# Values held as weights on column halves, the attention result turned back, and its mixing moved ahead of the feed-forward

### What does this kernel compute?

```python
x = _L0_xattn_ref(ctx_1024, x, trans_W, trans_b)     # alignment, 64 x 256 x 256
q, k, v = x, ctx_1024, ctx_1024
for i in range(3):
    # one layer, 4 heads of 64 columns
    Q, K, V = relu(q @ Wq[i] + bq[i]), relu(k @ Wk[i] + bk[i]), relu(v @ Wv[i] + bv[i])
    scores = einsum('hbqd,hbkd->hbqk', Qh, Kh) / sqrt(64)
    scores = where(key_mask == 0.0, NEG, scores)     # a key row whose sum is 0 is masked
    attn = softmax(scores) * query_mask
    out = einsum('hbqk,hbkd->hbqd', attn, Vh)        # the "mixing"
    enc = layer_norm(out + q, gamma[i], beta[i])
    enc = leaky_relu(enc @ Wff[i] + bff[i], 0.2) + enc
    q = k = v = enc
```

### What was edited?

The values become the weights, 64 columns of one head at a time. The turned probabilities stream, 256 columns in one go, and heads 0 and 1 (then 2 and 3) write partitions 0 to 63 and 64 to 127 of one bank. The result comes out turned, so ScalarE copies it to SBUF (`mix_out`), TensorE turns it back with four transposes (`back_0`, `back_1`), and VectorE scales it and adds the residual (`blend_0`, `blend_1`). The sums of the probabilities come out of the exponentials (`accum_out`), with a small correction for masked keys (`none_exp`, `weights`), in place of the column of ones. The mixing moves ahead of the feed-forward, whose two halves now write two banks, 7 and 6. `norm` moves behind the turning of the probabilities, and `values_out` ahead of it; the first step's special places in the list (k == 0, k == 4) go.

```diff
-                step("norm", feed)
-                step("norm_out", feed)
...
+                step("weights", attend)
                 step("turn_0", attend)
                 step("turn_1", attend)
                 step("turn_2", attend)
                 step("turn_3", attend)
+                step("norm", feed)
+                step("norm_out", feed)
                 step("norm_parts", feed)
                 step("keys", project)
                 step("row", project)
...
+                step("mix", attend)
+                step("mix_out", attend)
+                step("back_0", attend)
+                step("blend_0", attend)
                 step("align_turned", closing)
...
-                step("feed", feed)
+                step("feed_0", feed)
+                step("back_1", attend)
+                step("blend_1", attend)
+                if feed is not None:
+                    step("row_taken", project)
+                step("feed_1", feed)
                 step("feed_out", feed)
...
-                step("mix", attend)
...
+                for m in range(DT):
+                    for b, (t, n) in enumerate(blocks):
+                        for j in (m, m + 2):
+                            h = HEAD_OF_SLOT[j]
...
+                            rows = slice(DH * (h % 2), DH * (h % 2) + DH)
+                            mm = pe.matmul(ps[rows, BANK_MIX + m, 0:S], v[u.c][0:n, b, h, :], prob_t[0:n, j, b, :],
+                                           start=b == 0, stop=b == len(blocks) - 1)
+                    mm.then_inc(av_mm, 1)
+
+            def back(u, m):
+                pe.wait_ge(att_rd, u.n * DT + (m + 1))
                 for s in range(ST):
-                    for j in range(HEADS):
-                        h = HEAD_OF_SLOT[j]
...
-                        for b, (t, n) in enumerate(blocks):
-                            mm = pe.matmul(ps[:, BANK_MIX + s, h * VH:(h + 1) * VH], prob_t[0:n, j, b, s * P:(s + 1) * P],
-                                           v[u.c][0:n, b, h, :], start=b == 0, stop=b == len(blocks) - 1)
-                    mm.then_inc(av_mm, 1)
+                    mm = pe.transpose(ps[:, BANK_MIX + m, s * P:(s + 1) * P], att_t[:, m, s * P:(s + 1) * P], ident[:])
+                mm.then_inc(back_mm, 1)
...
                     act.activation(prob[:, s, j, 0:n], bank2(2 * s + j // 2)[:, j % 2, 0:n], ACT.Exp,
-                                   bias=nmax[:, s, j:j + 1]).then_inc(p_rd, 1)
+                                   bias=nmax[:, s, j:j + 1], accum_out=p_sum[:, s, j:j + 1]).then_inc(p_rd, 1)
+                if s == ST - 1:
+                    act.activation(none_exp[:], nmax[:], ACT.Exp).then_inc(nexp_rd, 1)
...
+            def mix_out(u):
+                for m in range(DT):
+                    act.wait_ge(av_mm, u.n * DT + (m + 1))
+                    act.wait_ge(back_mm, u.n * DT)
+                    act.activation(att_t[:, m, :], ps[:, BANK_MIX + m, 0:S], ACT.Copy).then_inc(att_rd, 1)
+
             def feed_out(u):
-                act.wait_ge(ff_mm, u.n + 1)
                 act.wait_ge(enc_rd, u.n * DT)
                 for m in range(DT):
-                    act.activation(ff[:, m, :], bank2(BANK_FF)[:, m, :], ACT.Identity, bias=col(COL_BFF, u.l, m)).then_inc(u_rd, 1)
+                    act.wait_ge(ff_mm, u.n * DT + (m + 1))
+                    act.activation(ff[:, m, :], bank2(BANK_FF[m])[:, m, :], ACT.Identity, bias=col(COL_BFF, u.l, m)).then_inc(u_rd, 1)
...
+            def weights(u):
...
+                dve.scalar_tensor_tensor(p_kept[:], none_exp[:], masked[:], p_sum[:], ALU.mult, ALU.add).then_inc(kept_rd, 1)
+                dve.wait_ge(kept_rd, u.n + 1)
+                dve.reciprocal(rsum[:], p_kept[:]).then_inc(rsum_rd, 1)
...
+            def blend(u, m):
+                dve.wait_ge(rscale_rd, u.n + 1)
+                dve.wait_ge(back_mm, u.n * DT + (m + 1))
                 for s in range(ST):
-
-                    recip = ps[:, BANK_MIX + s, HEADS * VH:HEADS * VH + HEADS]
-                    dve.wait_ge(av_mm, u.n * ST + (s + 1))
-                    dve.reciprocal(recip, mixed(s)[:, :, DH]).then_inc(rsum_rd, 1)
...
+                    for j in (m, m + 2):
+                        h = HEAD_OF_SLOT[j]
+                        at = s * P + DH * (h % 2)
+                        ins = dve.scalar_tensor_tensor(res[:, s, h * DH:(h + 1) * DH], ps[:, BANK_MIX + m, at:at + DH], rscale[:, s, j:j + 1],
                                                        enc_n[u.c][:, s, h * DH:(h + 1) * DH], ALU.mult, ALU.add)
```

More of the change, by code:

```diff
@@ L51, in build_program @@
     CTX_PAD = T_CTX + T_CTX % 2
-    VH = DH + 1
     assert D == 2 * P and S == 2 * P and DH == 64 and ALONE == 1 and T_CTX < P and ROUNDS > 3
@@ L100, in build_program @@
         kt = sb3("kt", [P, DT, S])
-        v = sb3("v", [P, ST, HEADS, VH])
+        v = sb3("v", [P, ST, HEADS, DH])
         xt_hi = sb("xt_hi", [P, DT, S], F32R)
@@ L120, in build_program @@
         none_keep = sb("none_keep", [P, 1])
+        some_keep = sb("some_keep", [P, 1])
+        masked = sb("masked", [P, 1])
         keep_v = sb("keep_v", [P, ST])
@@ L127, in build_program @@
         prob_t = sb("prob_t", [P, HEADS, ST, S])
+        p_sum = sb("p_sum", [P, ST, HEADS])
+        none_exp = sb("none_exp", [P, ST, HEADS])
+        p_kept = sb("p_kept", [P, ST, HEADS])
+        rsum = sb("rsum", [P, ST, HEADS])
         rscale = sb("rscale", [P, ST, HEADS])
+        att_t = sb("att_t", [P, DT, S])
         res = sb("res", [P, ST, D])
@@ L157, in build_program @@
         BANK_V, BANK_ROW = 6, 6
-        BANK_ZT, BANK_FF, BANK_AL_TURN = 7, 7, 7
+        BANK_ZT, BANK_AL_TURN = 7, 7
+        BANK_FF = (7, 6)
         BANK_AL_X = 0
@@ L184, in build_program @@
         nat_rd, keepq_rd, keepbf_rd, q_rd, kraw_rd, row_rd = (sem(s) for s in ("nat_rd", "keepq_rd", "keepbf_rd", "q_rd", "kraw_rd", "row_rd"))
-        kt_rd, none_rd, keepv_rd, vcol_rd, v_rd = (sem(s) for s in ("kt_rd", "none_rd", "keepv_rd", "vcol_rd", "v_rd"))
+        kt_rd, none_rd, keepv_rd, some_rd, v_rd = (sem(s) for s in ("kt_rd", "none_rd", "keepv_rd", "some_rd", "v_rd"))
         max_rd, p_rd, ptd_rd, pta_rd = (sem(s) for s in ("max_rd", "p_rd", "ptd_rd", "pta_rd"))
-        rsum_rd, rscale_rd, res_rd = (sem(s) for s in ("rsum_rd", "rscale_rd", "res_rd"))
+        masked_rd, nexp_rd, kept_rd, rsum_rd, rscale_rd = (sem(s) for s in ("masked_rd", "nexp_rd", "kept_rd", "rsum_rd", "rscale_rd"))
+        att_rd, back_mm, res_rd = (sem(s) for s in ("att_rd", "back_mm", "res_rd"))
         bn_rd, mv_rd, var_rd, std_rd, stde_rd, rstd_rd, z_rd = (
@@ L218, in projected_with, with fed_with @@
             return u.it * PER_ROUND + (u.c + 2 - PER_ROUND)
+        def fed_with(u):
+            if isinstance(u.it, int) and u.it == ROUNDS:
+                return u.n + 1
+            return u.n + 2
         def in_first_round(u):
@@ L283, in period @@
                     step("spread", feed)
-                    if k == 4:
-                        step("values_1", attend)
                     step("scores_1", attend)
                     step("exps_0", attend)
-                    if k != 4:
-                        step("values_1", attend)
+                    step("values_1", attend)
                     step("maxes_1", attend)
@@ L294, in period @@
                     step("natural_out", project)
+                    step("values_out", attend)
+                step("align_low", closing)
                 step("align_taken", opened_at(k - 1))
                 step("queries", project)
-                step("norm", feed)
-                step("norm_out", feed)
                 step("align_rest", closing)
-                if k == 0:
-                    step("align_split", opening)
                 step("keep", project)
[L303 to L306, removed]
+                step("weights", attend)
                 step("turn_0", attend)
@@ L317, in period @@
                 step("align_turn_out", closing)
-                if k > 0:
-                    step("queries_out", project)
+                step("queries_out", project)
                 step("keys_out", project)
                 step("row_out", project)
-                if k > 0:
-                    step("align_split", opening)
+                step("align_split", opening)
                 if closing is not None:
@@ L328, in period @@
                     step("align_add", closing)
+                step("mix", attend)
+                step("mix_out", attend)
+                step("back_0", attend)
+                step("blend_0", attend)
                 step("align_turned", closing)
-                if k == 0:
-                    step("align_scores", opening)
-                    step("align_probs", opening)
-                step("feed", feed)
+                step("feed_0", feed)
[4 more added lines that the diff above has]
+                step("feed_1", feed)
                 step("feed_out", feed)
-                if k > 0:
```

(114 more changed lines are left out.)

### Where does the old version spend its time?

How to read it: one execution, slowest core, us unless ns; L and a number is a source line. 1 busy time by engine, 2 the same in 40 slices (tenths; PEclk the granted TensorE clock), 3 DMA queues, 4 the chain that set the end, 5 groups by cost and what they waited for, 6 DMA issues and landing times.

```text
span 2943.0 us, 73005 instructions
## 1 busy us (share of the span) xinstructions
PE 2842.8 (97%) x23552; PEld 2635.4 (90%) x23552; DVE 2189.5 (74%) x8029; ACT 1912.8 (65%) x5889; POOL 1094.4 (37%) x1540
## 2 busy tenths in 40 slices
PE   7999999999999999999999999999999999999985
PEld 6999999999999999999999999999999999999874
DVE  6777777777777777777777777777777777777763
ACT  4666666666666666666666666666666666666652
POOL 3343434343333434343343434343333334343321
PEclk9999999999999999999999999999999999999986
DMA  2000000000010000000010100000000101000000
GB/s 90 2 29 6 26 9 22 18 13 24 7 30 1 30 5 26 15 16 24 7 30 1 30 5 26 12 19 18 13 24 7 30 2 29 5 26 15 5 12 4
DMA packets 62461, 52.39 MB, mean 18 GB/s; under 512 B 20450, under 2 KB 62114, under 8 KB 62116
## 3 DMA queue, kind: packets, MB, share of 16 engines
q1 hardware_dynamic: 62116, 47.69, 5.4%
HBM read 30.89 MB, written 16.78 MB: 16 GB/s over the span
## 4 chain that ended last, share of the span: by engine, by line
PE 83%; DVE 13%; issue 3%; ACT 1%; DMA 0%; POOL 0%; SPq 0%; DVEq 0%; POOLq 0%; ACTq 0%
PE ps L614 17%; PE ps L432 13%; PE ps L433 11%; PE ps L434 11%; PE ps L598 9%; PE ps L579 9%; PE ps L624 4%; DVE res L937 3%; DVE nmax L904 2%; PE ps L504 2%; PE ps L516 2%; PE ps L536 2%; PE ps L456 2%; DVE bn L914 2%; PE ps L563 1%
## 5 line engine op out<-in xcount | busy, mean ns | idle before, releaser
L732 ACT ACTIVATE prob<-ps,nmax 128x256 f32<-128x256 f32 (+1 forms) x1536 | 518.7, 431 | 438.9 <-DVE nmax L904 438.9
L904 DVE TENSOR_REDUCE nmax<-ps 128x2 f32<-128x512 f32 (+1 forms) x768 | 392.4, 560 | 15.9 <-PE ps L579 15.3
L598 PE MATMUL ps<-ident,prob 128*128 128x128 f32 (+1 forms) x2560 | 311.8, 273 | 1.3 <-ACT prob L732 1.3
L598 PEld LDWEIGHTS ps<-ident,prob 128*128 128x128 f32 (+1 forms) x2560 | 286.8, 142 | 1.9 <-ACT prob L732 1.9
L796 POOL TENSOR_TENSOR std<-var,half 128x2 f32<-128x2 f32 x192 | 134.4, 700 | 369.0 <-DVE var L918 369.0
L894 DVE TENSOR_SCALAR none_keep<-any_keep 128x1 f32<-128x1 f32 x192 | 29.6, 154 | 310.8 <-ACT keep_row L717 310.8
L910 DVE COPY prob_t<-ps 128x512 f32<-128x512 f32 (+1 forms) x384 | 224.9, 599 | 39.3 <-PE ps L598 30.4
L432 PE MATMUL ps<-ln_hi,w_hi 128*128 128x256 f32 x768 | 242.4, 316 | 8.0 <-DVE ln_lo L966 8.0
L792 POOL TENSOR_TENSOR kt_a<-kt_raw,keep_row 128x77 f32<-128x77 f32 (+1 forms) x132 | 77.0, 604 | 439.8 <-ACT keep_row L717 431.0
L752 ACT ACTIVATE ff<-ps,cols 128x256 f32<-128x256 f32 x384 | 160.7, 470 | 104.7 <-PE ps L434 104.7
L792 POOL TENSOR_TENSOR kt_c<-kt_raw,keep_row 128x256 f32<-128x256 f32 (+1 forms) x126 | 73.0, 601 | 400.0 <-ACT keep_row L717 400.0
(11 more groups left out here) (246 smaller groups left out, 9168.9 us busy)
## 6 DMA issues: line engine op xcount, KB each, us to landing
out_t<-final SPq DMA_DIRECT2D x64, 256.0 KB, 2.2
xt_a<-in_x_t SPq DMA_DIRECT2D x22, 256.0 KB
xt_b<-in_x_t SPq DMA_DIRECT2D x21, 256.0 KB
xt_c<-in_x_t SPq DMA_DIRECT2D x21, 256.0 KB
prob_t<-in_w_qkvf SPq DMA_DIRECT2D x6, 512.0 KB, 3.9
ct_a<-in_ctx_t SPq DMA_DIRECT2D x22, 77.0 KB
cn_a<-in_ctx_n SPq DMA_DIRECT2D x22, 77.0 KB
ct_b<-in_ctx_t SPq DMA_DIRECT2D x21, 77.0 KB
```

What stands on the lines that cost most here:

```text
L598: mm = pe.transpose(bank2(j)[0:n, b, s * P:(s + 1) * P], prob[:, s, j, t:t + n], ident[:])
L732: act.activation(prob[:, s, j, 0:n], bank2(2 * s + j // 2)[:, j % 2, 0:n], ACT.Exp, bias=nmax[:, s, j:j + 1]).then_inc(p_rd, 1)
L904: dve.tensor_reduce(nmax[:, s, 2 * pair:2 * pair + 2], bank2(2 * s + pair)[:, :, 0:n], AX.X, ALU.max, negate=True).then_inc(max_rd, 1)
```

### How long did it take before?

| | before |
|---|---|
| median of 3 runs | 2942.08 us (2940.29 to 2944.67) |
| profiled execution | 2944.87 us, span 2943.0 us |
| TensorE (PE) busy | 2842.8 us, 97% |
| VectorE (DVE) busy | 2189.5 us, 74% |
| ScalarE (ACT) busy | 1912.8 us, 65% |
| GpSimd (POOL) busy | 1094.4 us, 37% |
| chain that ended last | PE 83%, DVE 13%, issue 3%, ACT 1% |
| mean granted clock of TensorE | 0.987 of full speed |

### Faster or slower?

The edit saved 0.51% of the run time.

The kernel after takes 2927.51 us (median of 4 runs, 2923.83 to 2931.46) against 2942.41 us before. The ratio is 0.9949, with a 95% interval of 0.9935 to 0.9964: 0.5% faster, 15 us, where 77 us had been forecast.

The account below looks back on a forecast made before the run. The prediction took TensorE, busy for 97% of the span, to bound the kernel. Its work falls by 145 us, waits give back 60 to 95, leaving 50 to 85 us less: 2865 us, range 2770 to 2960.

Parts of the forecast that it names:

- 145 us less work on TensorE: Mixing and transposes back on TensorE: 1.0 us less in 128 units and 0.26 us less in 64.
- waits for ScalarE: TensorE waits 0.3 to 0.5 us in a period for ScalarE's first copy of the mixing: 60 to 95 us given back.
- the halves of the array overlap: In the mixing, column halves overlap as row halves do: 16 issues at 0.14 us, 2.2 us.
- The way to slower: Mixing's 16 issues take 3.5 us; TensorE has 0.3 us more in 128 units, 0.4 in 64: about 3010 us; slower 0.18.
- The sums in the exponentials add little to ScalarE: In ScalarE's exponentials, the added sums cost little, since ScalarE has a third of its time free; no size given.
- the 50 to 85 that the prediction's terms left: Whole kernel: 50 to 85 us less after the waits, somewhat more if the waits overlap.

### Why was the prediction wrong?

It forecast 2865 us, 77 us less than before. Its sum was 145 us less work on TensorE, of which 60 to 95 us would be given back in waits for ScalarE. The kernel took 2927.5 us, 15 us less: the direction and the wide range held, the size did not.

1. **The main cause: the return of TensorE's loop over rounds, for which the prediction had no term, became expensive.** The branch back to the loop's start takes 3.3 to 3.9 us in the kernel after, where it took 0.5 to 1.2 us before. The work still queued on TensorE when it starts is 1.6 us (2.1 us before) and does not cover it. So each of 18 returns left TensorE idle for 2.1 to 2.7 us, 43.2 us in all, with no wait for another engine. With TensorE's loop written out the kernel took 2884.1 us, and with the return only moved behind the mixing 2884.1 us as well: 43.4 us of the 62 that were missed. The same writing out in the kernel before gave 2 us. The moved return shows that the branch changed and not the cover: it takes 0.36 us, with 1.8 us of work queued. What goes with a long branch is a block of instructions that loads late. In each of the 18 returns a 16 KB block starts to load 0.9 to 1.5 us behind the branch's start; before the change it starts 1.1 to 1.8 us ahead of the branch, and with the return moved 6 to 8 us ahead. Why it is late in this kernel is open: no run moves the return in the code without moving it in the order of the work. The Trainium skill says, on the page "Runtime: NRT & Kernel Launch", section "Instruction fetch mechanics", that a taken branch to a target outside the fetched window has to fetch it before going on. The trace agrees: the branch ends 1.3 to 1.6 us after the block has landed, before the change and after it. That the block holds the branch's target is not shown.

2. **The work of TensorE was forecast well.** The prediction had the halves of the array overlap and put 145 us less on TensorE. Its busy time fell by 151 us (2842.8 to 2691.3), with the mixing at 1.95 us where 2.2 was forecast. The way to slower that it named, halves that do not overlap, did not happen. The page "TensorE: Matmul & The Clock Gate" of the Trainium skill, section "Part 3: Packing small matmuls — row/col tiling", says that small products on different tiles of the array run at the same time; the 0.12 us per issue against 0.22 over the whole array agrees.

3. **"The sums in the exponentials add little to ScalarE" was wrong.** ScalarE was idle for a third of the span before, and the prediction took that for slack. From the first exponential to the copies of the mixing ScalarE now works without a pause, and TensorE waits for what comes last. Eight exponentials with sums follow each other at 0.45 us, against 0.36 before, and a small one comes on top. With the return moved, leaving the sums out took the kernel from 2884.1 to 2802.9 us: they give back 81 us. With the return in its place they gave back 55 us, because without them the returns cost more.

4. **The wait for ScalarE was sized about right, in part by luck.** The prediction gave back 0.3 to 0.5 us in every period, 60 to 95 us, because the copies stand behind ScalarE's other evictions and the norm now comes later. TensorE's waits for the copies measure 62.8 us: longer than forecast, 0.58 us each, but in 108 of 192 periods alone, so the sum came right while its parts did not. The copies do stand there, but the norm's place is the smaller part of the reason: with the norm put back ahead of the turning (and the return moved) one of the four ordinary periods of a round lost its wait, 14.22 to 13.61 us, and the other three kept theirs. Without the sums all of them lost it. The norm's new place even pays: with the norm put back the kernel was slower, 2926.0 against 2884.1 us.

TensorE's idle time shows where its saved work went. It rose from 100 to 231 us (the span less the busy time), while the busy time fell by 151 us. Of the 131 us more, 63 are the waits for the copies and 43 the returns. Another 49 us, in short waits in the periods that project the 77-row layer, were not forecast either: 39 us ahead of a projection's first product (27.3 us in 42 places with no engine named, 12.1 us for GpSimd in 21) and 9 us ahead of the turning of the alignment. Two of these three periods became 0.55 us longer (14.64 to 15.2 us, 15.2 to 15.75), and no run took that apart. Waits for the normed rows fell by 31 us (43.8 to 12.9). With the return moved behind the mixing, 59 us were won, inside the 50 to 85 that the prediction's terms left.

### What carries over to other kernels?

When steps are moved around in a loop, look at the loop's return on the busiest engine, before and after: the time of the branch itself, what is queued ahead of it, and the gap behind it. The return is a term of its own, and it can go from under 1 us to over 3 us although no one touched the loop. Its place can be chosen apart from the order of the work, engine by engine. And an engine's share of idle time is no slack for a stretch in which it works without a pause; price an added operation by the distance of its neighbours in that stretch, and look at who waits for the last of them.

### What did the runs show that was not expected?

- The gap at the return can cost more than itself. In 3 of its 18 returns (the periods of 17.5 to 17.8 us) the kernel after goes on at a lower clock. The stretch with one of them, and TensorE in it:

```profile
946.00:963.73 17.73, 14.70 (x110) 12.27 (x109) 11.29 (x40) 11.43 (x41) 5.02 (x7) 0.90 0.06 19
```

```profile
950.54 0.28 PE L443 MATMUL ps<-ln_hi,w_lo 128*128 128x256 f32 x1
953.26 2.08 PE L592 MATMUL ps<-kt_c,qt_c 64*128 64x256 f32 x8 [2.44 <-issue]
...
955.65 0.41 PE L442 MATMUL ps<-w_lo,enc_hi_c 128*128 128x256 f32 x1
955.86 0.41 PE L443 MATMUL ps<-w_hi,enc_lo_c 128*128 128x256 f32 x1
```

The granted clock of the stretch is 0.90, and behind the gap products follow at 0.21 us where they take 0.12 elsewhere: TensorE runs at its lower level of 1.2 GHz for about three microseconds after having stood still. The length of the gap alone does not decide it: these three gaps are 2.2 to 2.5 us, and the longest of the 18, 2.7 us, kept the full clock. Without the sums, 14 of the 18 returns had this, and those periods took 17.2 to 19.1 us.

- With TensorE's loop written out the time repeats far better: four runs lie within 0.3 us, those of the kernel after within 7.6 us. Exposed returns are not the whole reason, since four runs with the return moved lie within 3.4 us, and 13 of the kernel before, whose returns were covered, within 6.8 us.
